# Two reorderings in the mixture-of-experts stage of a one-core attention and MoE kernel on Trainium2

## The chip, the cores and the metric

The kernel runs on one core of one Trainium2 chip. The metric is device time in microseconds of one execution: the median of three runs, with the lowest and the highest beside it. One further execution was taken with the hardware profiler; all rows below come from that one.

## The reference

`x` is 8 sequences of 1024 tokens with 128 channels, float32. The block is a post-norm transformer layer:

```
x1  = layernorm(x + attention(x))              16 heads of 8 channels, softmax, projection with bias
s   = sigmoid(x1 @ router_w.T)                 8 experts; the top 2 of s + router_bias are chosen
g   = s of the two chosen / their sum          spread to a weight for each of the 8 experts (comb)
sh  = (silu(x1 @ sw1) * (x1 @ sw3)) @ sw2      shared expert, hidden width 256
r   = sum over e of comb[:, e] * (gelu(x1 @ ew1[e]) @ ew2[e])     hidden width 128
out = layernorm(x1 + sh + r)
```

Neither layernorm has a gain or an offset.

## The kernel before

The program has stages: one that makes q, k and v; one for a rare range of inputs, which this data skips; the attention, which also runs the "front" of most chunks (projection, first norm, router, gates) in between; and the stage this change is in, which runs from about 1037 us of the span to its end. The engines each have their own instruction stream, written out by hand and fully unrolled in this last stage; they meet only through semaphores. Within an engine everything is in program order, so an instruction that waits holds back all that stands behind it on that engine.

**The last stage** takes the 8192 tokens in 16 chunks of 512 (u = 0 to 15). Data lie transposed, 128 channels by 512 tokens. For each chunk TensorE does 12 up-projections, `rise(u, 0)` to `rise(u, 11)` (lines 1014 to 1024): 0 to 3 are the two halves of sw1 and sw3, 4 to 11 are the eight experts. Each is three passes, of the high and low parts of weights and x (w_hi with xh, w_hi with xl, w_lo with xh), into one of four PSUM banks in turn. It also does nine down-projections, `fall(u, 0)` to `fall(u, 8)` (lines 1034 to 1045), all summed in one bank: fall 0 takes both halves of the shared expert (line 1041), fall n takes expert n-1 (line 1044) and waits until Vector has scaled that expert's hidden values (`scaled`). The falls lag the rises by six: fall 0 follows rise 6, fall 5 follows rise 11, and falls 6, 7 and 8 of a chunk follow rises 0, 1 and 2 of the next. After rise 5, `turn_sum(u - 1)` transposes the finished sum of the chunk before (line 1052).

**ScalarE** (lines 1078 to 1105) does two sigmoids for the shared expert (after rises 0 and 2), then the eight gelus (line 1100), each as soon as its rise is done. Sigmoid and gelu need different tables, and a table load stands ahead of each switch. Between gelu 4 and gelu 5 it makes `xh`, the high half of the next chunk's x (`split_hi`, line 1084).

**GpSimd** (lines 992 to 1010) makes `xl`, the low half of x (`split_lo`, line 998), once ScalarE has made xh; rise 0 of the next chunk waits for it (line 1017). It also takes the power -0.5 of a variance (`power`, line 635): of the first norm for the two chunks whose front falls in this stage (u = 0 and 1, `which` 0), and of the last norm of every chunk (`which` 1). `add_bias` (line 629) adds the projection's bias to x for those two chunks.

**Vector** (from line 1141) does, for chunk u: silu and gated of the first half (lines 1145 and 1151), for u below 2 a copy of the attention's output (`take_attn`), then for u above 0 the last two experts of the chunk before (`scale(u - 1, 6)` and `scale(u - 1, 7)`) and the sum with x1 (`add_x1`, line 1117), silu and gated of the second half, for u below 2 the first norm's sum and statistics, then scale 0 and 1, for u below 2 the first norm (line 578), `last_statistics(u - 1)` (lines 552 to 563), scale 2 and 3, `last_norm(u - 1)` (line 1132), scale 4 and 5, and for u below 2 the router's gates (lines 591 to 617). `scale` (line 1124) multiplies an expert's 128 x 512 hidden values by the token weights of that expert. `last_norm` and the first norm wait for GpSimd's power. With UPS = 12, LAG = 6 and E = 8, the loop `range(UPS - LAG, E)` is experts 6 and 7.

**SyncE's queue** loads the token weights spread over all partitions (`spread_comb`), two chunks ahead, once all eight scales of a chunk are done, and stores a chunk's result once its last norm is done.

Of the kernel before, what the change touches and what calls it, by code (L numbers as in the profile page):

```python
# [28 lines left out]
def wait(eng, sem, value):  # L29

    if isinstance(value, int) and value <= 0:
        return
    eng.wait_ge(sem, value)
# [40 lines left out]
def seq_postln_moe_kernel(nc: bass.Bass, xT, x, w_qkv, w_proj, b_proj, router_wT, router_bias,  # L74
# [6 lines left out]
    E = ew1.shape[0]  # L81
# [8 lines left out]
    CH = N // NC  # L90
    scale = float(D) ** -0.5
    ITS = GROUPS // 2
    STEPS = 2 * CH * NT
    CHUNKS = T // NC
    CT = NC // P
    UPS = 2 * SB + E
# [10 lines left out]
    with ExitStack() as top:  # L107
# [111 lines left out]
        with ExitStack() as ctx:  # L219
# [35 lines left out]
            @block.sync  # L255
            def _(sp):
                sp.dma_start(w_sb[:], w_qkv).then_inc(w_in, 16)

                def body(it, first, last):
                    for u in range(2):  # L260
                        sp.wait_ge(bound_out, count(it, 2, u + 1))
                        sp.dma_start(q_rows[bass.ds((it * 2 + u) * HEADS, HEADS), SHIFT:ROWS, :],
                                     bound[:, u].bitcast(F32)).then_inc(shift_stored[u], 16)
                        if first and u == 0:
                            store_parts(sp, 0, 0)
                            store_parts(sp, 0, 1)
                        if first and u == 1:
                            sp.wait_ge(k_stored, 16 * PRODUCTS)
                            load_k(sp, 0, 0)
                            load_k(sp, 1, 1)  # L270
                unrolled(B // 2, body)
                for u in range(2):
                    sp.wait_ge(shift_stored[u], B // 2 * 16)
# [233 lines left out]
        def x1T(n):  # L507

            return qk_all[:, n // CH, 1, n % CH * NC:(n % CH + 1) * NC]
# [38 lines left out]
        def statistics(dve, chain, which, src):  # L548

            st, mean, apart, ve = (x[:, which] for x in (st_2, mean_2, apart_2, ve_2))  # L550
            for t in range(CT):
                ins = dve.bn_stats(st[:, t], src[:, t])
            chain.step(ins)

            (mean_e, var_e), (mean_o, var_o) = ((st[:, :, 3 * i + 1], st[:, :, 3 * i + 2]) for i in range(2))
            dve.tensor_tensor(mean, mean_e, mean_o, ALU.add)
            dve.tensor_tensor(apart, mean_e, mean_o, ALU.subtract)
            chain.step(dve.tensor_tensor(ve, var_e, var_o, ALU.add))
            dve.tensor_scalar(mean, mean, 0.5, None, ALU.mult)
            dve.tensor_scalar(ve, ve, 1.0 / C, LN_EPS, ALU.mult, ALU.add)  # L560
            chain.step(dve.scalar_tensor_tensor(out=apart, in0=apart, scalar=0.25, in1=apart,
                                                op0=ALU.mult, op1=ALU.mult))
            dve.tensor_tensor(ve, ve, apart, ALU.add).then_inc(var_in[which], 1)  # L563
# [62 lines left out]
        def add_bias(pool, c, loaded):  # L626

            pool.wait_ge(tx_in[c], loaded)
            pool.tensor_tensor(x_t[:, c], x_t[:, c], pbias[:].unsqueeze(1).broadcast_to([P, CT, C]),
                               ALU.add).then_inc(x_biased, 1)  # L630

        def power(pool, n, which):

            pool.wait_ge(var_in[which], n + 1)
            pool.tensor_tensor(rstd_2[:, which], ve_2[:, which], neg_half[:], ALU.pow).then_inc(std_out[which], 1)  # L635
# [5 lines left out]
        def comb_of(n, e):  # L641

            if n % CH == 0:
                return wide[:, e * NC:(e + 1) * NC]
            return narrow[e // HALF_E][:, e % HALF_E * NC:(e % HALF_E + 1) * NC]
# [292 lines left out]
        with ExitStack() as ctx:  # L938
# [24 lines left out]
            LAG = 6  # L963
# [5 lines left out]
            def banks(i):  # L969
                return psum[:, i].rearrange("p (t c) -> p t c", t=CT)  # L970
# [21 lines left out]
            @block.gpsimd  # L992
            def _(pool):
                def split_lo(n):

                    pool.wait_ge(x_hi_out, n + 1)
                    wait(pool, up, UPS * (n - 1))
                    pool.tensor_tensor(xl[:, n % 2], x1T(n), xh[:, n % 2], ALU.subtract).then_inc(x_lo_out, 1)  # L998

                split_lo(0)  # L1000
                for n in range(CHUNKS):
                    if n < CH:
                        add_bias(pool, n, 16 * B)
                    if n + 1 < CHUNKS:
                        split_lo(n + 1)
                    if n < CH:
                        power(pool, EARLY + n, 0)
                    if n:
                        power(pool, n - 1, 1)
                power(pool, CHUNKS - 1, 1)  # L1010

            @block.tensor
# [94 lines left out]
            @block.vector  # L1107
            def _(dve):
                chain = Chain(dve, t_step)
                fronts = Chain(dve, f_step, FRONT_STEPS)  # L1110
                fronts.begin(B - 1, False)

                def add_x1(u):

                    dve.wait_ge(down, DOWNS * (u + 1))
                    wait(dve, sum_tr, u)
                    dve.tensor_tensor(u2T[:], psum[:, Y_BANKS[u % 2]], x1T(u), ALU.add).then_inc(summed, 1)

                def scale(u, e):

                    dve.wait_ge(gelu_out, E * u + e + 1)
                    if e % HALF_E == 0:
                        dve.wait_ge(comb_in[u % CH], 16 * (u // 2 + 1) if u % CH == 0 else 32 * (u // 2 + 1))
                    dve.tensor_tensor(act_h[:, e % 4], act_h[:, e % 4], comb_of(u, e), ALU.mult).then_inc(scaled, 1)  # L1124

                def last_norm(u):

                    v = u % 2
                    dve.wait_ge(std_out[1], u + 1)
                    wait(dve, stored[v], 16 * (u // 2))  # L1130
                    for t in range(CT):
                        ins = dve.tensor_scalar(o_t[:, v, t], banks(OUT_BANK)[:, t], mean_2[:, 1, t:t + 1],  # L1132
                                                rstd_2[:, 1, t:t + 1], ALU.subtract, ALU.mult)
                    ins.then_inc(normed, 1)

                def last_statistics(u):

                    dve.wait_ge(sum_tr, u + 1)
                    statistics(dve, chain, 1, banks(OUT_BANK))

                for u in range(CHUNKS):
                    m = EARLY + u
                    for s in range(SB):
                        dve.wait_ge(sig_h, SB * u + s + 1)
                        dve.tensor_tensor(silu[:, s % 2], psum[:, H_BANKS[2 * s % 4]], sig[:, s % 2],
                                          ALU.mult).then_inc(silu_out, 1)
                        dve.wait_ge(silu_out, SB * u + s + 1)
                        dve.wait_ge(up, UPS * u + 2 * s + 2)

                        wait(dve, down, DOWNS * (u - 1) + 1)  # L1150
                        dve.tensor_tensor(gated[:, s], psum[:, H_BANKS[(2 * s + 1) % 4]], silu[:, s % 2],  # L1151
                                          ALU.mult).then_inc(gated_out, 1)
                        if u < CH and s == 0:
                            take_attn(dve, m, 0)
                        if u and s == 0:
                            for e in range(UPS - LAG, E):
                                scale(u - 1, e)
                            add_x1(u - 1)
                    if u < CH:
                        first_sum(dve, fronts, m, u, 0)  # L1160
                    for e in range(UPS - LAG):
                        scale(u, e)
                        if u < CH and e == 1:
                            first_norm(dve, m)
                        if u and e == 1:
                            last_statistics(u - 1)
                        if u < CH and e == 3:
                            take_x1T(dve, m, 0)
                        if u and e == 3:
                            last_norm(u - 1)  # L1170
                    if u < CH:
                        gates(dve, fronts, m, False)
                for e in range(UPS - LAG, E):
                    scale(CHUNKS - 1, e)
                add_x1(CHUNKS - 1)
                last_statistics(CHUNKS - 1)
                last_norm(CHUNKS - 1)
# [30 lines left out]
```

## Time and profile before

| | |
|---|---|
| median of 3 runs | 1400.68 us (1400.3 to 1402.46) |
| the profiled execution | 1399.85 us, of which the span of instructions is 1398.2 us |
| TensorE busy | 1293.9 us (93% of the span) |
| ScalarE busy | 1122.3 us (80%) |
| Vector busy | 467.1 us (33%) |
| GpSimd busy | 88.0 us (6%) |
| TensorE's granted clock, mean | 0.98 of 2.4 GHz |
| the 16 DMA engines | 77 GB/s over the span |

Times in the rows are microseconds from the span's start. PE is TensorE, DVE is Vector, ACT is ScalarE, POOL is GpSimd, SP is SyncE. A timeline row gives start, duration, engine, line, operation, output<-inputs, shapes and count; in brackets stands how long the engine sat idle before it, and whose instruction ended that. The shares of busy time are means over stages with different limits, so they say little about this stage. Durations of one engine overlap where it is pipelined: a pass of TensorE lasts longer than the distance to the next pass's start.

### The profile page before, as it was taken

The numbers are of one execution on the slowest core, as the hardware profiler recorded it, in microseconds if no ns is written. First come the engines' busy times: TensorE is split into PE (matmuls) and PEld (weight loads), VectorE is DVE, ScalarE is ACT, GpSimd is POOL, SyncE is SP. The second block draws the span as 40 slices with busy tenths as digits, with TensorE's granted clock in tenths as the row PEclk, the third lists the DMA queues.
The fourth block names the chain that finished last, engine by engine and source line by source line (L and its number), as shares of the span: only waits on it lengthen the run. The fifth ranks groups of instructions, "written<-read, shape, count | busy, mean of one in ns | idle before, by whom it ended". The sixth has DMA issues, their size and how long they took to land. (4 is left out here: it accounts for less than half of the span.)

```text
span 1398.2 us, 20189 instructions
## 1 busy us (share of the span) xinstructions
PE 1293.9 (93%) x7964; PEld 522.3 (37%) x7964; DVE 467.1 (33%) x1309; ACT 1122.3 (80%) x1305; POOL 88.0 (6%) x110
## 2 busy tenths in 40 slices
PE   7789999999999999999999999999976789888987
PEld 4322223333333333333333333333334455555554
DVE  4402003213232321422223232132235555565555
ACT  4569999999999999999999999999952244444442
POOL 0000000001000001000000000010000111101101
PEclk9989999999999999999999999999988899999999
DMA  6515203112310402131141031130011122332330
GB/s 208 151 32 170 61 27 100 52 35 72 106 36 27 125 27 62 50 103 35 39 134 41 27 113 40 35 120 29 9 61 60 69 103 109 128 135 83 128 128 23
DMA packets 45314, 108.25 MB, mean 77 GB/s; under 512 B 7456, under 2 KB 26784, under 8 KB 42144
## 3 DMA queue, kind: packets, MB, share of 16 engines
q1 hardware_dynamic: 44064, 102.72, 22.8%
q10 hardware_dynamic: 1152, 4.19, 0.9%
q8 instruction: 64, 1.05, 0.3%
q14 instruction: 34, 0.28, 0.1%
HBM read 73.08 MB, written 33.82 MB: 76 GB/s over the span
## 5 line engine op out<-in xcount | busy, mean ns | idle before, releaser
L884 ACT ACTIVATE p_sb<-psum 128x1024 f32<-128x1024 f32 x1024 | 940.9, 1086 | 17.3 <-PE psum L794 17.3
L810 PE MATMUL psum<-p_sb,v_w 128*32 128x512 f32 x4096 | 547.5, 607 | 0.7 <-ACT p_sb L884 0.7
L794 PE MATMUL psum<-q_sb,k_sb 32*128 32x512 f32 x2048 | 373.3, 496 | 11.3 <-ACT p_sb L884 11.3
L794 PEld LDWEIGHTS psum<-q_sb,k_sb 32*128 32x128 f32 x2048 | 159.8, 182 | 390.7 <-ACT p_sb L884 351.5
L1044 PE MATMUL psum<-act_h,e 128*128 128x512 f32 x256 | 137.4, 621 | 40.9 <-DVE act_h L1124 40.9
L1100 ACT ACTIVATE act_h<-psum 128x512 f32<-128x512 f32 x128 | 76.5, 598 | 115.8 <-PE psum L1022 114.2
L914 DVE COPY o_sb<-psum 128x512 f32<-128x512 f32 x64 | 44.3, 692 | 363.5 <-PE psum L810 363.5
L1022 PE MATMUL psum<-xh,w_hi 128*128 128x512 f32 x192 | 136.7, 712 | 7.9 <-POOL xl L998 7.9
L810 PEld LDWEIGHTS psum<-p_sb,v_w 128*32 128x32 f32 x4096 | 80.7, 108 | 127.5 <-issue 123.4
L917 DVE RECIPROCAL r_sb<-psum 128x16 f32<-128x16 f32 x64 | 16.5, 257 | 223.2 <-PE psum L818 223.2
L1092 ACT ACTIVATE sig<-psum 128x512 f32<-128x512 f32 x32 | 19.1, 597 | 88.5 <-PE psum L1022 88.5
L1022 PE MATMUL psum<-xh,w_lo 128*128 128x512 f32 x192 | 76.8, 400 | 0.0
L1022 PE MATMUL psum<-xl,w_hi 128*128 128x512 f32 x192 | 76.7, 400 | 0.0
L1044 PEld LDWEIGHTS psum<-act_h,e 128*128 128x128 f32 x256 | 47.1, 194 | 62.7 <-DVE act_h L1124 52.9
L635 POOL TENSOR_TENSOR rstd<-ve,neg_half 128x4 f32<-128x4 f32 x32 | 33.0, 1033 | 410.2 <-DVE ve L563 410.2
L1022 PEld LDWEIGHTS psum<-xh,w_hi 128*128 128x128 f32 x192 | 37.4, 195 | 44.6 <-issue 35.0
L1022 PEld LDWEIGHTS psum<-xl,w_hi 128*128 128x128 f32 x192 | 37.4, 195 | 36.2 <-issue 34.6
L818 PEld LDWEIGHTS psum<-ident,o_sb 128*128 128x128 f32 x256 | 26.8, 140 | 54.6 <-issue 54.6
L1124 DVE TENSOR_TENSOR act_h<-act_h,parts 128x512 f32<-128x512 f32 x64 | 42.5, 686 | 6.0 <-ACT act_h L1100 5.9
L755 POOL COPY v_w<-va 128x256 f32<-128x256 f32 x32 | 12.7, 398 | 501.6 <-PE psum L810 501.6
L818 PE MATMUL psum<-ident,o_sb 128*128 128x128 f32 x256 | 42.0, 287 | 0.9 <-DVE o_sb L914 0.9
L998 POOL TENSOR_TENSOR xl<-qk_all,xh 128x512 fp32r<-128x512 f32 x16 | 20.3, 1266 | 322.8 <-ACT xh L1084 322.8
(102 smaller groups left out, 805.2 us busy)
## 6 DMA issues: line engine op xcount, KB each, us to landing
q_sb<-q_rows SPq DMA_DIRECT2D x32, 512.0 KB, 3.8
parts<-comb_rows SPq DMA_DIRECT2D x8, 2048.0 KB, 7.0
q_rows<-parts SPq DMA_DIRECT2D x24, 512.0 KB, 5.0
k_rows<-parts SPq DMA_DIRECT2D x24, 512.0 KB, 5.2
k_sb<-k_rows SPq DMA_DIRECT2D x128, 96.0 KB
q_sb<-comb_rows SPq DMA_DIRECT2D x8, 1024.0 KB, 4.8
k_sb<-comb_rows SPq DMA_DIRECT2D x8, 1024.0 KB, 6.9
x_sb<-in_xT ACTq DMA_DIRECT2D x8, 512.0 KB, 5.1
```

Source lines behind the costliest of these rows:

```text
L635: pool.tensor_tensor(rstd_2[:, which], ve_2[:, which], neg_half[:], ALU.pow).then_inc(std_out[which], 1)
L794: mm = pe.matmul(psum[:, 2 * slot(p) + hh], k_sb[rows, u, t * P:(t + 1) * P].bitcast(F32R), q_sb[rows, u, c * NC:(c + 1) * NC].bitcast(F32 ...
L810: mm = pe.matmul(psum[32 * j:32 * j + 32, 6 + o % 2], v_w[:, u, t, j, :], p_sb[:, s % EXP_SLOTS, j, :], start=(t == 0), stop=(t == NT - 1))
L818: mm = pe.transpose(psum[:, 6 + o % 2, t * P:(t + 1) * P], o_sb[:, o % 2, t * P:(t + 1) * P], ident[:])
L884: act.activation(p_sb[:, s % EXP_SLOTS, 2 * pair:2 * pair + 2, :], psum[:, 2 * slot(p):2 * slot(p) + 2, :], ACT.Exp).then_inc(exps, 1)
L914: dve.tensor_copy(o_sb[:, o % 2], psum[:, 6 + o % 2]).then_inc(o_out, 1)
L998: pool.tensor_tensor(xl[:, n % 2], x1T(n), xh[:, n % 2], ALU.subtract).then_inc(x_lo_out, 1)
L1022: mm = pe.matmul(psum[:, H_BANKS[n % 4]], w[:, cols], x_part[:, u % 2], start=(i == 0), stop=(i == 2))
L1044: mm = pe.matmul(y, e2[:, n - 1], act_h[:, (n - 1) % 4], start=False, stop=(n == E))
L1092: act.activation(sig[:, s % 2], psum[:, H_BANKS[2 * s % 4]], ACT.Sigmoid).then_inc(sig_h, 1)
L1100: act.activation(act_h[:, e % 4], psum[:, H_BANKS[(2 * SB + e) % 4]], ACT.Gelu).then_inc(gelu_out, 1)
L1124: dve.tensor_tensor(act_h[:, e % 4], act_h[:, e % 4], comb_of(u, e), ALU.mult).then_inc(scaled, 1)
```

## The change

On Vector, `scale(u - 1, 6)` and `scale(u - 1, 7)` move from behind silu and gated of the first half of chunk u to ahead of them. On GpSimd, both powers of a step move ahead of `split_lo(n + 1)`. Nothing is added or removed.

```diff
                 for n in range(CHUNKS):
                     if n < CH:
                         add_bias(pool, n, 16 * B)
-                    if n + 1 < CHUNKS:
-                        split_lo(n + 1)
-                    if n < CH:
                         power(pool, EARLY + n, 0)
                     if n:
                         power(pool, n - 1, 1)
+                    if n + 1 < CHUNKS:
+                        split_lo(n + 1)
                 power(pool, CHUNKS - 1, 1)
...
                 for u in range(CHUNKS):
                     m = EARLY + u
+                    if u:
+                        for e in range(UPS - LAG, E):
+                            scale(u - 1, e)
                     for s in range(SB):
                         dve.wait_ge(sig_h, SB * u + s + 1)
...
                         if u < CH and s == 0:
                             take_attn(dve, m, 0)
                         if u and s == 0:
-                            for e in range(UPS - LAG, E):
-                                scale(u - 1, e)
                             add_x1(u - 1)
```

## Rows read from the trace of the kernel before

**Rows 1.** Busy time by stretch: window, its length, PE, PEld, DVE, ACT, POOL, clock, DMA

```profile
500.00:530.00 30.00, 30.00 (x220) 9.83 (x212) 9.95 (x39) 30.00 (x34) 1.36 (x2) 1.00 0.08 24
...
1256.28:1276.48 20.20, 17.91 (x61) 10.79 (x60) 11.39 (x29) 9.06 (x13) 2.23 (x2) 1.00 0.29 104
1107.20:1111.50 4.30, 4.29 (x8) 2.38 (x8) 0.55 (x1) 0.89 (x2) 0.00 (x0) 0.53 0.66 225
```

**Rows 2.** Who waited for whom in the last stage: total us, times, longest

```profile
DVE o_t L1132 <- POOL rstd L635: 49.1, 14, 3.7
PE psum L1044 <- DVE act_h L1124: 40.9, 28, 5.6
...
PE psum L531 <- DVE u L578: 10.3, 2, 5.6
```

**Rows 3.** Timeline of TensorE, end of chunk 9 and start of chunk 10

```profile
1265.92 1.12 PE L1044 MATMUL psum<-act_h,e 128*128 128x512 f32 x2 [0.85 <-DVE act_h L1124]
1266.48 0.79 PE L1022 MATMUL psum<-xh,w_hi 128*128 128x512 f32 x1
...
1267.35 0.40 PE L1022 MATMUL psum<-xh,w_lo 128*128 128x512 f32 x1
1267.58 1.02 PE L1044 MATMUL psum<-act_h,e 128*128 128x512 f32 x2
1268.04 0.80 PE L1022 MATMUL psum<-xh,w_hi 128*128 128x512 f32 x1
...
1270.74 1.12 PE L1044 MATMUL psum<-act_h,e 128*128 128x512 f32 x2 [1.44 <-DVE act_h L1124]
```

**Rows 4.** Timeline of Vector in the same stretch

```profile
1258.19 0.16 DVE L563 TENSOR_TENSOR ve<-ve,apart 128x4 f32<-128x4 f32 x1
...
1263.91 1.36 DVE L1132 TENSOR_SCALAR o_t<-psum,mean,rstd 128x128 f32<-128x128 f32 x4 [3.69 <-POOL rstd L635]
...
1268.41 0.69 DVE L1145 TENSOR_TENSOR silu<-psum,sig 128x512 f32<-128x512 f32 x1 [1.94 <-ACT sig L1092]
...
1270.00 1.28 DVE L1124 TENSOR_TENSOR act_h<-act_h,k_sb 128x512 f32<-128x512 f32 x2
```

**Rows 5.** Timeline of GpSimd in the same stretch

```profile
1261.64 1.27 POOL L998 TENSOR_TENSOR xl<-qk_all,xh 128x512 fp32r<-128x512 f32 x1 [17.97 <-ACT xh L1084]
1262.87 1.00 POOL L635 TENSOR_TENSOR rstd<-ve,neg_half 128x4 f32<-128x4 f32 x1
```

**Rows 6.** Timeline of ScalarE in the same stretch

```profile
1265.72 1.28 ACT L1092 ACT_TABLE_LOAD   x1
1267.78 0.60 ACT L1092 ACTIVATE sig<-psum 128x512 f32<-128x512 f32 x1 [0.78 <-PE psum L1022]
```

**Rows 7.** Timeline of GpSimd in the last chunk, 15

```profile
1379.63 1.39 POOL L635 TENSOR_TENSOR rstd<-ve,neg_half 128x4 f32<-128x4 f32 x1 [14.76 <-DVE ve L563]
```

**Rows 8.** Timeline of Vector in chunk 15

```profile
1381.33 1.36 DVE L1132 TENSOR_SCALAR o_t<-psum,mean,rstd 128x128 f32<-128x128 f32 x4
```

**Rows 9.** Timeline of TensorE in chunk 15

```profile
1386.11 3.59 PE L1044 MATMUL psum<-act_h,e 128*128 128x512 f32 x8
```

**Rows 10.** Timeline of TensorE in chunk 0, after rise 8

```profile
1056.78 1.11 PE L531 MATMUL psum<-ident,u 128*128 128x128 f32 x4 [5.61 <-DVE u L578]
...
1060.41 1.02 PE L1044 MATMUL psum<-act_h,e 128*128 128x512 f32 x2
```

**Rows 11.** Timeline of Vector in chunk 0 and the start of chunk 1

```profile
1047.84 0.16 DVE L563 TENSOR_TENSOR ve<-ve,apart 128x4 f32<-128x4 f32 x1
...
1054.68 2.05 DVE L578 TENSOR_SCALAR u<-u,mean,rstd 128x128 f32<-128x128 f32 x4 [5.46 <-POOL rstd L635]
...
1071.13 0.65 DVE L1145 TENSOR_TENSOR silu<-psum,sig 128x512 f32<-128x512 f32 x1
...
1073.02 1.28 DVE L1124 TENSOR_TENSOR act_h<-act_h,parts 128x512 f32<-128x512 f32 x2
```

**Rows 12.** DMA issues: size of each, median us to landing

```profile
parts<-comb_rows SPq DMA_DIRECT2D x8, 2048.0 KB, 7.0
```

## The prediction

> **What bounds the kernel now.** I first read busy time by stretch, to see whether TensorE is the bound where the change sits [rows 1]. In the attention it is busy for 30.00 of 30.00 us, so nothing is to be had there. One chunk of the last stage lasts 20.20 us (1256.28 to 1276.48, from one fall 0 to the next), and TensorE is busy for 17.91 of them, ScalarE for 9.06, Vector for 11.39, GpSimd for 2.23. No engine is full, so the chunk is set by order and waiting. The waits of the stage name the culprit [rows 2]: TensorE sat 40.9 us, in 28 waits, ahead of falls, until Vector had scaled an expert, and 10.3 us in two waits ahead of the transposes of x1, until Vector had normalized. Vector itself sat 49.1 us in 14 waits until GpSimd had the power for the last norm. The timelines then show why, in chunk 9 and the start of chunk 10.
>
> First wait. Vector has the variance of the last norm at 1258.35 (1258.19 + 0.16) [rows 4]. GpSimd does not take its power then: it stands at `split_lo`, which waits for xh and runs from 1261.64 to 1262.91; the power ends at 1263.87 [rows 5]. Vector sits 3.69 us and starts the norm at 1263.91, and scales 4 and 5 come after it [rows 4]. Fall 5 needs scale 4 and starts at 1265.92, after 0.85 us of idle [rows 3].
>
> Second wait. Vector then sits 1.94 us, from 1266.47 to 1268.41, until ScalarE has the sigmoid [rows 4], while gelu 7 was done when the next table load began, at 1265.72 [rows 6]. Scales 6 and 7 start only at 1270.00, behind silu and gated [rows 4], and fall 7 starts at 1270.74, after 1.44 us of idle [rows 3]. Both gaps stand 13 times: 13 x (0.85 + 1.44) = 29.8 of the 40.9 us. The other 11.1 us are two waits of about 5.6 us at fall 7 of chunks 0 and 1, where the gates stand on Vector ahead of silu.
>
> **The change in the steady chunks.** What one gap costs is read from where a step would have begun [rows 3]. A pass starts 0.23 us after the start of the last one of a rise (1267.35 to 1267.58) though that one lasts 0.40, so a wait delays by its idle time plus 0.17 (I take 0.16, as some last 0.39); and after a wait the next rise starts 0.56 us behind the fall (1265.92 to 1266.48) instead of 0.46 (1267.58 to 1268.04), 0.10 more. So the first gap costs 0.85 + 0.26 = 1.11 us, the second 1.44 + 0.26 = 1.70 us.
>
> *The power first.* The last chunk already shows this part, as there GpSimd has no low half to make: its power starts at 1379.63 and ends at 1381.02 [rows 7], Vector's norm follows scale 3 at 1381.33 without idle time [rows 8], and fall 5 starts at 1386.11 without any [rows 9]. Six chunks of 20.20 us earlier, that norm would start at 1260.13; with its 1.36 us, scale 4 (half of 1.28 us) ends at 1262.2, and fall 5 could start at 1265.92 - 1.01 = 1264.91: 2.7 us to spare, so the whole first gap goes. What is queued behind the power on GpSimd is the low half. Its power ends near 1259.8, ahead of xh at 1261.6, so the low half still ends at 1262.91; rise 0 of the next chunk needs it, and would start at 1266.48 - 1.11 = 1265.37, 2.46 us later. That cover hides it; each us beyond it would cost one.
>
> The power takes 1.39 us in the last chunk and 1.00 in chunk 9 [rows 5, 7]; the longer one started while a scale ran, the shorter one while Vector was idle. I take 1.39, the case that will hold everywhere; between the two the sum does not move, since 2.7 us are spare. The page "SBUF — State Buffer" of the Trainium skill, in "Who interferes with whom", says that a Vector instruction with two SBUF inputs and a GpSimd one that reads SBUF exclude each other, the later one waiting until the earlier is done; this speaks against the change, as scales will now lie beside the power and the low half. By that rule the sum would be the same as long as the spare times hold; the 0.39 us agrees with it, and the collision below is what it would do beyond them.
>
> *Scales 6 and 7 first.* Two scales take 1.28 us and need gelus 6 and 7, done by 1265.72 [rows 4, 6]. ScalarE still has 1.28 us of table load and 0.60 of sigmoid between gelu 7 and the sigmoid's end, 1.88 together [rows 6]. So silu, which waits for that sigmoid, is delayed by nothing: the wait for gelu 7 now stands ahead of it on Vector, but ScalarE can't finish the sigmoid before that gelu. Fall 7 needs scale 6 and would start at 1270.74 - 1.60 - 1.11 = 1268.03; both scales are done by 1265.72 + 1.28 = 1267.0, so the second gap goes whole, too, and the next to be late on Vector is silu, for which TensorE has time until rise 4. Behind scales 6 and 7 stand silu, gated, and the sum with x1, which waits for fall 8 and moves up with it.
>
> The chunk would then last 20.20 - 1.11 - 1.70 = 17.39 us, filled by TensorE. SyncE's queue is moved, too: the copy of token weights waits for scale 7 and the store for the last norm, and both start earlier. A copy of 2 MB lands in 7.0 us [rows 12] and is needed a chunk later, so it stays hidden at 17.39 us. Sum of this part: 13 x (1.11 + 1.70) = **36.5 us**.
>
> **The first chunks.** In chunk 0 the first norm's variance is ready at 1048.0, but its power stands behind the low half of chunk 1, and Vector sits 5.46 us [rows 11]. TensorE waits 5.61 us ahead of x1's transposes, which start at 1056.78, 5.77 us (with the 0.16) after 1051.01 [rows 10]. With the power first, the norm starts near 1048.0 + 1.39 = 1049.4. Its 2.05 us there, beside GpSimd's add of the bias, is an upper bound; that add stands behind the low half now, so a plain norm like the last one, 1.36 us, is nearer, and ends at 1050.8, ahead of 1051.01. The wait goes whole; with 2.05 it would leave 0.4 us. After it, TensorE ran at a lower clock: transposes, a fall and a rise took 3.63 us (1056.78 to 1060.41). In a steady chunk fall and rise take 1.56 (1266.48 to 1268.04) [rows 3], and I allow 0.35 for four 128-column transposes, between one 512-column pass (0.23) and twice that: 1.91, so 1.72 saved. Chunk 0 gives 5.77 + 1.72 = 7.5 us. Chunk 1 waits 10.3 - 5.6 = 4.7 us at the same place [rows 2]: 4.7 + 0.16 + 1.72 = 6.6 us. GpSimd there takes two powers ahead of the low half; they wait for Vector's statistics only, and the low half has a few us in hand.
>
> At fall 7 of chunks 0 and 1, the gates stay ahead of the scales, so most of the 5.6 us wait stays. Only silu, gated and the copy of the attention's output are no longer between: 1.89 us in chunk 1 (1071.13 to 1073.02) [rows 11], and two of those three, 1.26 us, in chunk 2. Together 3.2 us. After such a wait the granted clock read 0.53 of full speed, the lower of 1.2 and 2.4 GHz, over 4.30 us [rows 1]. I keep that cost, as waits of about 4 us remain; if the clock no longer fell there, up to 4 us more would be saved. Part sum: 7.5 + 6.6 + 3.2 = **17.3 us**.
>
> **Sum.** 36.5 + 17.3 = 53.8 us. The profiled execution took 1399.85 us, 1.65 more than its span, so 1346.0 after; the median of the three runs stands 0.83 above it, which gives **1347 us**.
>
> **Rivals.**
> *The forecast:* both gaps go. For it: chunk 15, a run of the first part inside the trace. Its own range is 1342 to 1353: 4 us less for the clock, 6 more for the 0.4 us of chunk 0 and some 0.4 us left in each chunk.
>
> *Collision on GpSimd and Vector.* The low half (1.27 us) now lies beside scales 4 and 5. If each excluded the other for its whole length, scale 4 could come 1.27 us late, less than the 2.7 to spare; held a second time by as much again and the power's 1.39, scale 4 would be 3.9 us late, fall 5 by 1.2, 13 x 1.2 = 16 us: 1363. Against: chunk 15, where the scales beside the power keep their place.
>
> *Only the power helps.* If scales 6 and 7 were held by something that the order doesn't show, 13 x 1.70 + 3.2 = 25 us stay: 1372. Were the four slots of act_h what is short, both gaps would stay and the first chunks alone win: 1400.7 - 17.3 = 1383. The page "Perfetto Trace Analysis" of the Trainium skill, in "Optimization Strategy", says that a gap that repeats like this can mean too few buffers for the next tile. Against both: the waits end with scales 4 and 6, whose gelus are long done, so no slot is awaited [rows 2, 3, 4]. I give the two 6% together.
>
> *No change.* Another wait ends last at each place, and the time stays within 0.2%, about what a measurement of this kernel can tell from no change.
>
> *Slower.* The low half now depends on Vector's statistics, through GpSimd's queue. If they came late, rise 0 would wait at each of 14 chunk boundaries. It loses more than the gain only when the power starts after 1258.35 + 1.8 (to xh) + 2.46 + 2.81 = 1265.4, 7 us later than the variance stands today; a us more gives 1400.7 + 14 = 1415. Against: nothing ahead of the statistics on Vector becomes later.
>
> **How the numbers follow.** Forecast 0.82, collision 0.07, scales held or buffers 0.06, no change 0.02, slower 0.03. The likeliest gives 1347. The range 1341 to 1358 holds the forecast with its bounds and a light collision, and leaves out less than 2 in 10. Faster by over 0.2%: 0.82 + 0.07 + 0.06 = 0.95; within 0.2%: 0.02; slower: 0.03.
>
> **What would show it.** Right: chunk length 17.4 us, TensorE's waits for act_h down from 28 to two of about 4 us, no wait for the first norm, the last norm without a wait, the power at 1.39 us, silu still right behind the sigmoid. Wrong: a new wait of rise 0 for xl, of fall 5 or 7 for a scale, or scales longer than 0.69 us.

## The result and the profile after

The changed kernel takes 1348.09 us, the median of four runs (1346.62 to 1348.61), against 1400.49 us, the median of four runs of the kernel before. Over the runs of both the ratio is 0.9622, with a 95% interval from 0.9605 to 0.9638. The profiled execution's span is 1345.0 us, 53.2 us shorter. One run of the kernel before, beside two of the experiments below, was in a slow state (1866.92 us at a mean granted clock of 0.555) and is left out everywhere. Line numbers of the last stage are one lower for TensorE and ScalarE, and for Vector's scale and last norm.

Busy time by stretch, kernel after: one steady chunk, from one fall 0 to the next, and the stretch after fall 7 of chunk 0. Columns as in [rows 1].

```profile
1202.71:1220.07 17.36, 17.36 (x61) 10.92 (x60) 12.00 (x29) 9.06 (x13) 2.96 (x2) 1.00 0.36 136
1064.52:1070.56 6.04, 6.04 (x10) 3.46 (x11) 3.38 (x6) 1.88 (x2) 0.00 (x0) 0.51 0.79 302
```

A chunk went from 20.20 to 17.36 us, and TensorE is now busy for the whole of it, at its full clock: it has become the bound. Vector and GpSimd are busier than before in a shorter chunk (12.00 and 2.96 us against 11.39 and 2.23) for the same work, so some of their instructions have become longer.

Who waited for whom in the last stage, kernel after (total us, times, longest):

```profile
PE psum L1043 <- DVE act_h L1123: 7.9, 2, 4.2
...
DVE o_t L1131 <- POOL rstd L635: 1.1, 1, 1.1
...
DVE u L578 <- POOL rstd L635: 0.6, 2, 0.3
```

TensorE's waits for scaled experts fell from 28 to two, 40.9 to 7.9 us, Vector's waits for the last norm's power from 49.1 to 1.1 us, and the wait ahead of x1's transposes is gone [rows 2]. The timelines of one steady chunk show the order at work. TensorE, kernel after:

```profile
1211.33 1.02 PE L1043 MATMUL psum<-act_h,e 128*128 128x512 f32 x2
1211.79 0.79 PE L1021 MATMUL psum<-xh,w_hi 128*128 128x512 f32 x1
...
1214.44 1.02 PE L1043 MATMUL psum<-act_h,e 128*128 128x512 f32 x2
```

These are fall 5, rise 0 of the next chunk and fall 7. None has idle time ahead of it, where fall 5 and fall 7 had 0.85 and 1.44 us [rows 3]. GpSimd, kernel after:

```profile
1204.86 1.39 POOL L635 TENSOR_TENSOR rstd<-ve,neg_half 128x4 f32<-128x4 f32 x1 [12.59 <-DVE ve L563]
1208.06 1.58 POOL L998 TENSOR_TENSOR xl<-qk_all,xh 128x512 fp32r<-128x512 f32 x1 [1.82 <-ACT xh L1083]
```

The power now follows the variance at once and ends 1.8 us before the low half can start. The power takes 1.39 us, as it did in chunk 15 before [rows 7]; the low half takes 1.58 us instead of 1.27 [rows 5] and ends at 1209.64, 2.15 us ahead of rise 0. Vector, kernel after:

```profile
1206.55 1.36 DVE L1131 TENSOR_SCALAR o_t<-psum,mean,rstd 128x128 f32<-128x128 f32 x4
1207.83 0.68 DVE L1123 TENSOR_TENSOR act_h<-act_h,parts 128x512 f32<-128x512 f32 x1
1209.05 1.14 DVE L1123 TENSOR_TENSOR act_h<-act_h,parts 128x512 f32<-128x512 f32 x1 [0.55 <-ACT act_h L1099]
1210.61 0.69 DVE L1123 TENSOR_TENSOR act_h<-act_h,parts 128x512 f32<-128x512 f32 x1 [0.42 <-ACT act_h L1099]
1212.16 0.69 DVE L1123 TENSOR_TENSOR act_h<-act_h,parts 128x512 f32<-128x512 f32 x1 [0.86 <-ACT act_h L1099]
1214.07 0.69 DVE L1147 TENSOR_TENSOR silu<-psum,sig 128x512 f32<-128x512 f32 x1 [1.22 <-ACT sig L1091]
```

The norm needs no wait (3.69 us before [rows 4]). Scale 4 follows at once, and scales 5 to 7 each come right behind their gelu; scale 5 takes 1.14 us, beside the low half. Silu still waits for its sigmoid, 1.22 us, so the two scales ahead of it cost it nothing. ScalarE, kernel after:

```profile
1212.14 1.28 ACT L1091 ACT_TABLE_LOAD   x1
1213.44 0.60 ACT L1091 ACTIVATE sig<-psum 128x512 f32<-128x512 f32 x1
```

The sigmoid now starts straight after the table load, where it used to wait 0.78 us for rise 0 [rows 6]. In chunks 0 and 1, TensorE, kernel after:

```profile
1051.10 0.60 PE L531 MATMUL psum<-ident,u 128*128 128x128 f32 x4
...
1053.08 1.02 PE L1043 MATMUL psum<-act_h,e 128*128 128x512 f32 x2
...
1064.52 2.08 PE L1043 MATMUL psum<-act_h,e 128*128 128x512 f32 x2 [3.73 <-DVE act_h L1123]
...
1091.35 2.08 PE L1043 MATMUL psum<-act_h,e 128*128 128x512 f32 x2 [4.16 <-DVE act_h L1123]
```

The transposes of x1 start without a wait, and fall 3 follows 1.98 us later (3.63 before [rows 10]). The two waits left are those of fall 7 behind the gates.

### The profile page after: what moved, and what is told of

Read it like the earlier page. It is cut to its first block and busy times, and to the rows that moved or that the text cites. A ratio compares the mean times of both kernels' runs of the same rounds, so it can differ in the third digit from the quotient of the medians.

```text
span 1345.0 us, 20189 instructions
## 1 busy us (share of the span) xinstructions
PE 1284.2 (95%) x7964; PEld 522.8 (39%) x7964; DVE 474.2 (35%) x1309; ACT 1122.3 (83%) x1305; POOL 99.3 (7%) x110
## 5 line engine op out<-in xcount | busy, mean ns | idle before, releaser
L1043 PE MATMUL psum<-act_h,e 128*128 128x512 f32 x256 | 133.2, 604 | 7.9 <-DVE act_h L1123 7.9
L917 DVE RECIPROCAL r_sb<-psum 128x16 f32<-128x16 f32 x64 | 16.4, 257 | 223.1 <-PE psum L818 223.1
L635 POOL TENSOR_TENSOR rstd<-ve,neg_half 128x4 f32<-128x4 f32 x32 | 38.8, 1213 | 605.0 <-DVE ve L563 605.0
L1123 DVE TENSOR_TENSOR act_h<-act_h,parts 128x512 f32<-128x512 f32 x64 | 47.1, 740 | 17.6 <-ACT act_h L1099 17.5
L569 DVE TENSOR_TENSOR u<-psum,x_t 128x512 f32<-128x512 f32 x16 | 11.0, 690 | 84.4 <-PE psum L522 84.4
```

The costliest lines, as they stand in the source:

```text
L1043: mm = pe.matmul(y, e2[:, n - 1], act_h[:, (n - 1) % 4], start=False, stop=(n == E))
```

## The experiments

Each kernel was compared with the kernel before on the same chip: the kernel before took 1401.71 us (median) beside most of them, and 1401.25 us beside the two with a longer low half. In the text, times within the stage are counted from the start of rise 0 of chunk 0 to fall 0 of chunk 2 (the "first chunks": 76.06 us before, 59.66 after), and from there to fall 0 of chunk 15 (13 steady chunks: 262.60 before, 225.76 after).

### The power alone

```diff
-                    if n + 1 < CHUNKS:
-                        split_lo(n + 1)
                     if n < CH:
                         power(pool, EARLY + n, 0)
                     if n:
                         power(pool, n - 1, 1)
+                    if n + 1 < CHUNKS:
+                        split_lo(n + 1)
```

> Only GpSimd's order changes; Vector keeps silu and gated ahead of scales 6 and 7. Theory (two separate gaps, each closed by its own move): the 0.85 us wait ahead of fall 5 and the waits for the first norm go, the 1.44 us wait ahead of fall 7 stays; the chunk lasts 20.20 - 1.11 = 19.1 us and the time is 1400.5 - 13 x 1.11 - 7.5 - 6.6 = 1372 us. Rival (one gap in two places: the order on Vector alone sets the chunk): fall 7 waits longer by what fall 5 gains, the chunk stays at 20.2, only the first chunks win: 1386. Rival (buffers are short): 20.2 as well.

Measured: 1373.45 us, ratio 0.9804 (0.9789 to 0.9819). A chunk lasts 249.18 / 13 = 19.17 us. Waits of this kernel, and the timeline of all engines ahead of one fall 7:

```profile
PE psum L1043 <- DVE act_h L1123: 31.1, 15, 5.7
```

```profile
1149.20 1.28 ACT L1091 ACT_TABLE_LOAD   x1
1150.49 0.60 ACT L1091 ACTIVATE sig<-psum 128x512 f32<-128x512 f32 x1
...
1151.12 0.69 DVE L1144 TENSOR_TENSOR silu<-psum,sig 128x512 f32<-128x512 f32 x1 [3.87 <-ACT sig L1091]
...
1152.46 1.28 DVE L1123 TENSOR_TENSOR act_h<-act_h,parts 128x512 f32<-128x512 f32 x2
...
1153.19 0.70 PE L1043 MATMUL psum<-act_h,e 128*128 128x512 f32 x1 [1.53 <-DVE act_h L1123]
```

Thirteen waits are gone, the ones ahead of fall 5; the 13 ahead of fall 7 stay and have grown from 1.44 to 1.53 us. The first gap is one of its own, and neither the order on Vector alone nor a shortage of buffers makes it. The 0.09 us is the sigmoid: it has no idle time ahead of it any more, as rise 0 comes earlier but the table load does not (9.44 us after fall 0 in both kernels), and with silu ahead of the scales fall 7 waits for it. That is why the 13 chunks win 13.4 us here and not 14.4.

### The scales alone

```diff
                     m = EARLY + u
+                    if u:
+                        for e in range(UPS - LAG, E):
+                            scale(u - 1, e)
...
                         if u and s == 0:
-                            for e in range(UPS - LAG, E):
-                                scale(u - 1, e)
                             add_x1(u - 1)
```

> Only Vector's order changes; GpSimd keeps the low half ahead of the powers. Theory: the 1.44 us wait goes, the 0.85 us wait and the first-norm waits of 5.6 and 4.7 us stay; the chunk lasts 20.20 - 1.70 = 18.5 us and the time is 1400.5 - 13 x 1.70 - 3.2 = 1375 us. The gains of this run and of the power alone add up to that of both, within 2 us. Rival (scales 6 and 7 are held by something else, or slots are short): 20.2 us and 1397. Rival (one move frees both gaps): one of the two runs comes out near 1350.

Measured: 1379.06 us, ratio 0.9841 (0.9826 to 0.9856), 4 us above what was expected. Waits of this kernel:

```profile
DVE o_t L1132 <- POOL rstd L635: 49.2, 14, 3.7
PE psum L1044 <- DVE act_h L1124: 19.0, 15, 4.2
```

The steady part is as expected: the 1.44 us waits are gone, the 0.85 us ones stay, and a chunk lasts 240.42 / 13 = 18.49 us, 22.2 us in all. The 4 us are the 3.2 us of the first chunks, which did not come, and about 1 us by which the kernel before stood higher beside these runs (1401.71 against 1400.5). The two waits at fall 7 did fall, to 3.73 and 4.16 us, 3.24 us in all; but from rise 0 to fall 0 of chunk 2 the kernel takes 76.56 us, 0.5 more than before. From fall 7 to the next fall 0 it takes 9.37 and 8.60 us where the kernel before takes 8.21 and 7.68; the same instructions run there, for longer at the lower clock. That is 2.1 us; the other 1.7 lie in the stage's other slow stretches. One of them comes before anything that the edit moves: rise 0 to fall 0 of chunk 0 takes 8.92 us instead of 8.23, with the same instructions behind the same wait of 7.92 us. So the longer stretches can't be laid to the shorter waits, and what made them longer is not shown. The two gains, added by their medians, make 50.9 us of the 52.4, within the 2 us that were expected; added by their traces, they make 48.5 of the 53.2; of that difference 1.2 us are the sigmoid's, in the steady chunks, and 3.5 are in the first ones.

### The powers of the first norms alone

```diff
-                    if n + 1 < CHUNKS:
-                        split_lo(n + 1)
                     if n < CH:
                         power(pool, EARLY + n, 0)
+                    if n + 1 < CHUNKS:
+                        split_lo(n + 1)
                     if n:
                         power(pool, n - 1, 1)
```

> On the kernel before, only the powers of the two first norms go ahead of the low half; the last norm's powers stay behind it, and Vector's order stays. Theory: chunks 0 and 1 win 7.5 + 6.6 = 14.1 us, the chunk stays at 20.20: 1386 us. Rival (the first chunks' waits reappear at fall 7 behind the gates): the wait ahead of x1's transposes goes, the wait at fall 7 grows by as much, and the time is within 3 us of 1400.

Measured: 1387.63 us, ratio 0.9905 (0.989 to 0.992). The first chunks win 13.4 us, as much as with all the powers first, and a chunk stays at 20.20 us. TensorE in this kernel, at x1's transposes and fall 7 of chunks 0 and 1:

```profile
1052.03 0.60 PE L531 MATMUL psum<-ident,u 128*128 128x128 f32 x4
...
1067.38 2.08 PE L1043 MATMUL psum<-act_h,e 128*128 128x512 f32 x2 [5.65 <-DVE act_h L1123]
...
1079.93 0.60 PE L531 MATMUL psum<-ident,u 128*128 128x128 f32 x4
...
1094.68 2.07 PE L1043 MATMUL psum<-act_h,e 128*128 128x512 f32 x2 [5.17 <-DVE act_h L1123]
```

The waits ahead of x1's transposes are gone, and those at fall 7 did not grow (5.65 and 5.48 us before). So the gain of the power's move has two parts that don't touch: about 13.4 us in chunks 0 and 1, and as much again in the 13 others.

### GpSimd kept busy: the low half made twice and three times

```diff
+                    for i in range(1):
+                        wait(pool, spare_out, 1 * n + i)
+                        pool.tensor_tensor(spare[:], x1T(n), xh[:, n % 2], ALU.subtract).then_inc(spare_out, 1)
                     pool.tensor_tensor(xl[:, n % 2], x1T(n), xh[:, n % 2], ALU.subtract).then_inc(x_lo_out, 1)
```

(The second kernel has `range(2)` and `2 * n + i`; the spare tile and its semaphore are declared further up.) This tests the cover that the low half was said to have, and the collision with the scales.

> On the kernel after, GpSimd makes each low half once more into a spare tile ahead of the real one, which takes its queue 1.25 us longer per chunk. Theory (the low half is covered: it ends at 1209.64 and rise 0 starts at 1211.79, 2.15 us later, and scales that it holds have time): the chunk stays at 17.37 us; only the very first low half, which TensorE waits for at the start of the stage, costs 1.25: 1348.1 + 1.3 = 1349.4 us. Rival (GpSimd's queue or its collisions with the scales are on the path): 1.25 us in each of 13 to 15 chunks, 1365 to 1368.

> The same with two spare subtractions ahead of the real one, 2.5 us per chunk. Theory: the cover of 2.15 us is used up; without any collision rise 0 would wait 2.5 - 2.15 + 0.1 = 0.45 us, with each of the three subtractions held by a scale for 0.3 to 0.6 us up to 1.8 us; 13 chunks: the chunk lasts 17.8 to 19.2 us and the time is 1348.1 + 2.5 + 6 to 24 = 1357 to 1374 us, with a new wait of rise 0 for xl. Rival (much more room than the spare time says): 1350.6. Rival (on the path from the first us): 1380 or more.

Measured, twice: 1350.34 us, ratio 0.9637 (0.9619 to 0.9654), and a chunk of 17.37 us. GpSimd and Vector in one of its chunks:

```profile
1228.76 1.58 POOL L1002 TENSOR_TENSOR spare<-qk_all,xh 128x512 fp32r<-128x512 f32 x1 [1.82 <-ACT xh L1088]
1230.31 1.72 POOL L1003 TENSOR_TENSOR xl<-qk_all,xh 128x512 fp32r<-128x512 f32 x1
```

```profile
1229.75 1.14 DVE L1128 TENSOR_TENSOR act_h<-act_h,k_sb 128x512 f32<-128x512 f32 x1 [0.54 <-ACT act_h L1104]
1231.30 1.28 DVE L1128 TENSOR_TENSOR act_h<-act_h,k_sb 128x512 f32<-128x512 f32 x1 [0.41 <-ACT act_h L1104]
1232.86 0.69 DVE L1128 TENSOR_TENSOR act_h<-act_h,k_sb 128x512 f32<-128x512 f32 x1 [0.28 <-ACT act_h L1104]
```

Each subtraction and the scale beside it lengthen one another: 1.58 and 1.72 us instead of 1.27, 1.14 and 1.28 instead of 0.69. And the chunk does not become longer: the spare time takes all of it. `xl` ends at 1232.03, 0.45 us ahead of rise 0 at 1232.48. What becomes longer is the start: rise 0 of chunk 0 waits 9.15 us for its low half instead of 7.92, and the first chunks take 60.53 us instead of 59.66.

Measured, three times: 1362.39 us, ratio 0.9727 (0.971 to 0.9744), and a chunk of 18.34 us (fall 0 at 1229.53 and 1247.87). TensorE in one of its chunks, rise 0:

```profile
1239.88 0.50 PE L1026 MATMUL psum<-xh,w_hi 128*128 128x512 f32 x1 [0.70 <-POOL xl L1003]
```

Now the cover is used up, and rise 0 waits 0.70 us for xl, which with what comes before and after a wait costs 0.97 us per chunk. The point from which GpSimd's queue decides lies between the two runs, and the change stands 2.15 us away from it.

### The gates later: what was left

```diff
+            sg_of = (sg, sb("sg_1", [P, CT, E], ctx=ctx))
...
                         for e in range(UPS - LAG, E):
                             scale(u - 1, e)
+                        if 1 < u <= CH + 1:
+                            last_norm(u - 2)
...
-                        if u and e == 3:
+                        if (u, e) in ((1, 5), (2, 3)):
+                            gates(dve, fronts, m - 1, False, sg_of[u - 1])
+                        if u > CH and e == 3:
                             last_norm(u - 1)
-                    if u < CH:
-                        gates(dve, fronts, m, False)
```

> On the kernel after, the router's gates of chunks 0 and 1 move into the next chunk (after scale 5 of chunk 1, after scale 3 of chunk 2), with a second tile for the sigmoids, and the last norms of chunks 0 and 1 move behind scales 6 and 7. Theory (what is left at fall 7 of chunks 0 and 1 is the 4.3 us of gates ahead of the scales, plus the lower clock after it): waits of 3.73 and 4.16 us go, with 0.16 each, and the slow stretches after them, about 3.3 and 1.5 us: 1348.1 - 13 = 1335 us, or 1337 if 1 to 2 us of gates show elsewhere; the granted clock stays at 1.00 from chunk 1 on. Rival (the gates only move their stall, as Vector has no room for them): a new wait of 2 to 4 us ahead of falls 5 to 7 in chunks 1 and 2, time 1343 to 1348.

Measured: 1335.98 us, ratio 0.9538 (0.9525 to 0.9551), by the two ratios about 12 us below the changed kernel, and the fastest of all. Waits of this kernel, TensorE at the two that are left, and a stretch that covers chunk 1:

```profile
PE psum L1044 <- ACT act_h L1100: 0.6, 1, 0.6
PE psum L1044 <- DVE act_h L1124: 0.5, 1, 0.5
```

```profile
1081.16 1.13 PE L1044 MATMUL psum<-act_h,e 128*128 128x512 f32 x2 [0.47 <-DVE act_h L1124]
...
1096.34 1.13 PE L1044 MATMUL psum<-act_h,e 128*128 128x512 f32 x2 [0.64 <-ACT act_h L1100]
```

```profile
1060.00:1090.00 30.00, 29.53 (x120) 19.51 (x119) 26.95 (x83) 13.52 (x21) 4.86 (x4) 1.00 0.31 115
```

Vector has room for the gates elsewhere, if not quite for all of them. The wait of 3.73 us is gone, and of the 4.16 us 0.47 are left. The wait of 0.64 us is a new one, at fall 5 of chunk 2. Its row names ScalarE, but that gelu was done at 1091.67; fall 5 needs scale 4, which Vector starts only at 1095.63, behind the gates. Chunk 2 takes 18.28 us for it, 0.91 more than a steady chunk.

The granted clock stays at 1.00 in this stretch, and the first chunks take 47.71 us, 11.95 less than after the change. Waits fell by 7.4 us there (7.89 to 0.47). The rest is time that was spent at the lower clock behind them: from fall 7 to the next fall 0 this kernel takes 6.52 and 5.75 us, the changed one 9.45 and 7.16.

## Why the prediction held, and where it did not

The forecast was 1347 us in a range of 1341 to 1358; 1348.1 was measured, 53.2 us less in span where 53.8 were worked out. The sum came that close because its misses are small and of opposite sign, 0.3 us more than forecast in the steady chunks and 0.9 less in the first ones.

**The steady chunks** came out as worked out: 17.39 us forecast, 17.37 measured (225.76 / 13), 36.5 us forecast, 36.8 measured. That each gap had its own cause was shown by undoing either move: with the power alone the second gap stays, with the scales alone the first. The sizes of the two parts hold only together. By itself the power's move gives 13.4, since the sigmoid's table load then sets fall 7; with scales 6 and 7 ahead of silu, fall 7 no longer waits for the sigmoid.

**The low half's end** is a step that missed without consequence. The prediction had it at the same place and 1.27 us long; it takes 1.58, scale 5 takes 1.14, and the spare time ahead of rise 0 is 2.15 us, not 2.46. "Scales longer than 0.69 us" stood among the signs of a wrong forecast, and they came without harm. The collision of the rival is there, but on scale 5, 0.45 us longer, where the rival had scale 4. Its price is nothing as long as the cover lasts, as the doubled low half shows, and the tripled one shows that it does end. By the rule of "SBUF — State Buffer" in the Trainium skill ("Who interferes with whom"), such instructions exclude each other. The trace agrees: scale 4 starts first and keeps its 0.68 us, the low half ends 1.13 us after it, and scale 5 ends 0.55 us after the low half, against 1.27 and 0.69 us alone.

**The first chunks** were forecast at 17.3 us and gave 16.4. Chunk 0 up to fall 3 gave 7.4 of 7.5 (21.59 us from rise 0 before, 14.23 after), and the term for chunk 1's first norm 6.5 of 6.6 (12.49 us from fall 0 to fall 3 before, 5.95 after). The two shifts of fall 7 behind the gates gave 1.9 and 1.3, as worked out. What missed is the cost that the prediction kept unchanged, and for which it allowed only less: TensorE's stretch at the lower clock after fall 7. Behind fall 7 of chunk 0 it became longer, 6.04 us to the projection instead of 4.81, although the wait ahead of it was 1.9 us shorter. The kernel before, columns as in [rows 1]:

```profile
1073.75:1078.56 4.81, 4.81 (x11) 2.88 (x11) 1.04 (x2) 1.40 (x2) 0.00 (x0) 0.65 0.71 272
```

Behind fall 7 of chunk 1 the time to the next fall 0 became 0.5 us shorter (7.68 before, 7.16 after). What sets the length is not settled. It did not follow the wait: behind the same wait of 3.7 us, the time from fall 7 to the next fall 0 was 9.45 us here, 9.37 with the scales alone, 9.24 with the low half made twice and 8.04 with it made three times; behind the same 4.16 us it was 7.16, 8.60, 8.67 and 8.08. No run varied it by itself.

**The rivals.** Only the power helping (1372) and short buffers (1383) fall with the two single moves. "Perfetto Trace Analysis" of the Trainium skill ("Optimization Strategy") names buffers as what a repeated gap can mean; for this gap the runs show another cause, as 13 waits of 1.44 us vanished with no buffer added. The slower case, GpSimd's queue, needs 2.15 us more per chunk before it costs anything.

## What to carry to other kernels

When no engine is full in a repeating stage, look at what each in-order queue does while it waits: an instruction whose inputs are ready, standing behind one whose inputs are not, can move ahead at no cost if what waits for the other one has time. Work out that time first, as the distance from the end of the displaced work to its first user; it says how much collision or delay the move can bear. And count a wait of TensorE that makes its clock fall at more than its idle time: here 7.4 us of such waits took 12 us with them.

## What the runs showed of the hardware

A power of 128 x 4 values on GpSimd takes 1.39 us in the steady chunks after the change, where it starts beside a scale, and 1.00 in those before, where Vector is idle. A subtraction of 128 x 512 takes 1.27 us alone and 1.58 to 1.77 beside scales; a scale takes 0.69 alone and, in the steady chunks, 1.14 to 1.40 beside a subtraction.

After a wait of 3.73 us TensorE's granted clock stood near the lower of its two levels (0.51 over the next 6.04 us), and after one of 5.48 us too (0.53 over 4.30 us [rows 1]). In the steady chunks before, with waits of 0.85 and 1.44 us, it read 1.00. The time from fall 7 of chunk 0 to the next fall 0 was 8.21 us after a wait of 5.65 and 9.45 after one of 3.73.
